# Slot lists from step functions instead of one-hots, with the first weight splits moved and four pad blocks

**Profiler page.** How to read it: one execution, slowest core, us unless ns; L and a number is a source line. 1 busy time by engine, 2 the same in 40 slices (tenths; PEclk the granted TensorE clock), 3 DMA queues, 4 the chain that set the end, 5 groups by cost and what they waited for, 6 DMA issues and landing times. The chain is left out here.

```text
span 1590.8 us, 26542 instructions
## 1 busy us (share of the span) xinstructions
PE 1453.5 (91%) x6469; PEld 1081.1 (68%) x6470; DVE 1157.2 (73%) x2083; ACT 923.7 (58%) x1402; POOL 1061.8 (67%) x655
## 2 busy tenths in 40 slices
PE   7999978999999999999977459989999999998995
PEld 3444455676666666666645138878888988887895
DVE  5777788788888888888878895656566666665653
ACT  5766687667666666766647474444444554444442
POOL 2222178899999999999940525666666676666674
PEclk9999889999999999999998659999999999999998
DMA  8232256889898899989879306899888998988875
GB/s 302 82 120 96 107 150 152 165 180 229 187 194 199 201 191 195 222 183 196 177 155 341 101 20 165 183 199 194 194 195 189 209 202 197 197 195 187 198 137 101
DMA packets 105040, 281.91 MB, mean 177 GB/s; under 512 B 16241, under 2 KB 18450, under 8 KB 93714
## 3 DMA queue, kind: packets, MB, share of 16 engines
q0 software_dynamic: 43520, 155.57, 49.7%
q1 hardware_dynamic: 58946, 121.09, 25.3%
q10 hardware_dynamic: 2512, 4.52, 0.8%
HBM read 151.87 MB, written 133.46 MB: 179 GB/s over the span
## 5 line engine op out<-in xcount | busy, mean ns | idle before, releaser
L1138 POOL TENSOR_TENSOR B_E<-B_dtu,B_BC 128x512 f32<-128x512 f32 (+3 forms) x121 | 307.2, 2614 | 18.3 <-DMA B_BC<-bc_d 18.3
L2052 POOL DMA_INDIRECT out_x<-D_y,D_rows x144 | 236.3, 1641 | 81.3 <-issue 42.9
L871 ACT ACTIVATE bank<-B_dtv,negA 128x512 f32<-128x512 f32 x256 | 173.2, 688 | 159.8 <-DVE B_E L1006 96.7
L1006 DVE TENSOR_TENSOR_SCAN B_E<-bank,B_E 128x512 f32<-128x512 f32 x192 | 230.1, 1213 | 44.2 <-ACT bank L871 37.6
L1144 POOL TENSOR_TENSOR B_E<-B_E,B_BC 128x1536 f32<-128x1536 f32 x64 | 231.1, 3611 | 31.3 <-DVE B_E L1006 25.6
L2017 POOL DMA_INDIRECT D_rows<-rows_d,D_source x144 | 157.3, 1092 | 135.4 <-DMA out_x<-D_y,D_rows 66.0
L788 PE MATMUL bank<-B_Wd,B_inter 128*128 128x512 f32 x512 | 229.1, 601 | 9.0 <-DVE X L993 5.2
L1881 ACT ACTIVATE D_xT_hi<-bank 128x512 fp32r<-128x512 f32 x147 | 87.7, 596 | 227.2 <-PE bank L1790 226.9
L1801 PE MATMUL bank<-W_gu_hi,D_xT_hi 128*128 x584 | 201.9, 346 | 16.7 <-ACT D_xT_hi L1881 16.7
L1943 DVE TENSOR_TENSOR D_xT_lo<-bank,D_xT_hi 128x512 fp32r<-128x512 f32 x147 | 101.3, 689 | 136.8 <-ACT D_xT_hi L1881 128.3
L1802 PE MATMUL bank<-W_gu_lo,D_xT_hi 128*128 x584 | 198.9, 341 | 0.0
(11 more groups left out here) (317 smaller groups left out, 3300.1 us busy)
## 6 DMA issues: line engine op xcount, KB each, us to landing
y_d<-B_E POOLq DMA_DIRECT2D x64, 1024.0 KB, 10.5
B_BC<-bc_d SPq DMA_DIRECT2D x128, 256.0 KB, 6.3
W_raw_gu<-in_wgu SPq DMA_DIRECT2D x64, 384.0 KB
W_raw_d<-in_wd SPq DMA_DIRECT2D x64, 256.0 KB
X<-in_x SPq DMA_DIRECT2D x4, 1024.0 KB, 8.9
y_d<-A_du SPq DMA_DIRECT2D x4, 1024.0 KB, 4.0
dt_d<-A_dtv SPq DMA_DIRECT2D x4, 1024.0 KB, 4.0
dtu_d<-A_dtu SPq DMA_DIRECT2D x4, 1024.0 KB, 4.5
```

What stands on the lines that cost most here:

```text
L871: act.activation(dA[m % 2][:, :], dtv[:, c, :], ACT.Exp, scale=negA[:, c, n:n + 1]).then_inc(dA_done, 1)
L1006: v.tensor_tensor_scan(state, dA[m % 2][:, :], E[:, s % NR, c, :], 0.0, ALU.mult, ALU.add).then_inc(s_done, 1)
L1138: g.tensor_tensor(E[:, s % NR, c:end, :], dtu[:, at:at + end - c, :], spread(BC[op % NBC][:, :], end - c), ALU.mult).then_inc(dbu_done, 1)
L2052: g.indirect_dma_start(a["out"], bass.IndirectOffsetOnAxis(ap=rows[i][:, ROW - 1:ROW].bitcast(U32), axis=0), ysb[:, i, :], None, compute_o ...
```

**Old kernel.**

- time, median of 3: 1587.22 us (1585.77 to 1589.38)
- profiled execution: its own time, its span: 1592.58 us, 1590.8 us
- TensorE, VectorE, ScalarE, GpSimd busy: 91%, 73%, 58%, 67% of the span
- TensorE clock granted, mean: 0.952
- block C in the timeline: 830 to 947 us

**Computes.**

```python
x = x + _L1_xattn_ref(ctx_1024, _layernorm(x), ...)      # scan; ends in y * silu(z)
# _L1_ffn_ref on _layernorm(x): 2048 tokens, 32 experts, top 8
routing_weights = jax.nn.softmax(x2d @ gate_kernel, axis=-1)
routing_weights, selected_experts = jax.lax.top_k(routing_weights, TOP_K)
routing_weights = routing_weights / jnp.sum(routing_weights, axis=-1, keepdims=True)
# every token goes through its 8 experts (512 -> 2 x 192, silu(w0) * w1, 192 -> 512),
# and the 8 results are summed with these weights
```

**Change tried.**

- The tile one-hots become steps. ScalarE makes six of the eight columns with one `Sign` each (before: four, by `Abs` and a joint `Relu`), VectorE two with one `is_ge` (before: four, with two operations). The token number moves to `hot_s`, as a second operation of each of its eight comparisons (token + 1 for the six columns of Sign, whose step is 2 high, and twice that for the other two). The matmuls have 170 columns instead of 168, and at the end differences of neighbouring columns are taken.
- The split of expert 0 is made earlier (its load, the copies on ScalarE and the subtraction on GpSimd); the subtraction for expert 1 goes from GpSimd in block C to VectorE at the start of block D.
- The inverse root of the last batch's variance comes from a bit trick and three Newton steps on VectorE instead of ScalarE's Sqrt and a reciprocal.
- There are four blocks of pad rows, taken by tiles in turn, and padding tiles no longer set DRAIN. The pad block of the output is stored four times over. The other half of DRAIN (neighbouring tiles whose token ranges meet) stays.
- In block D VectorE's first `turn_lo` stands before the arithmetic for DRAIN.

```diff
@@ sync
+            W.load(sp, 0, 0)
             for dst, name in consts:
...
             load_y(3)
-            W.load(sp, 0, 0)
...
-            sp.dma_start(out[NT * P:NT * P + P, :], pad[:, 0:D]).then_inc(stored, 16)
+            sp.dma_start(out[NB * L:NB * L + PADS * P, :].rearrange("(t p) n -> p t n", p=P), blank).then_inc(stored, 16)
...
@@ gpsimd
+            W.clear(g, 0).then_inc(W.cleared, 1)
...
-            split(0)
-            split(1)
+            g.wait_ge(W.gu_hi_done, 1)
+            g.wait_ge(x2_done, LT + 1)
+            g.tensor_tensor(W.slot(W.gu_lo, 0), W.slot(W.raw_gu, 0), W.slot(W.gu_hi, 0), ALU.subtract).then_inc(W.gu_split, 1)
+            g.wait_ge(W.d_hi_done, 1)
+            g.wait_ge(x2_done, 2 * LT + 1)
+            g.tensor_tensor(W.slot(W.d_lo, 0), W.slot(W.raw_d, 0), W.slot(W.d_hi, 0), ALU.subtract).then_inc(W.d_split, 1)
...
-            step(g.tensor_scalar(meta[:, DRAIN, :], ev, float(NE), None, ALU.is_ge))
+            step(g.tensor_scalar(meta[:, DRAIN, :], ev, 0.0, None, ALU.mult))
@@ vector
-            W.clear(v, 0).then_inc(W.cleared, 1)
+            v.wait_ge(stats, 3)
...
+            def closer():
+                step(v.scalar_tensor_tensor(out=part[:, :], in0=guess[:, :], scalar=1.0, in1=guess[:, :], op0=ALU.mult, op1=ALU.mult))
+                step(v.scalar_tensor_tensor(out=part[:, :], in0=part[:, :], scalar=-0.5, in1=rstd[:, :], op0=ALU.mult, op1=ALU.mult))
+                step(v.scalar_tensor_tensor(out=guess[:, :], in0=part[:, :], scalar=1.5, in1=guess[:, :], op0=ALU.add, op1=ALU.mult))
...
+            step(v.tensor_scalar(seed, rstd[:, :].bitcast(I32), 1, None, ALU.logical_shift_right))
+            step(v.tensor_scalar(seed, seed, -1.0, RSQRT_SEED, ALU.mult, ALU.add))
+            closer()
+            closer()
             gate(0)
+            closer()
...
-                    i = v.tensor_scalar(hot_s[t % 2][:, k, :], iota_s[:, :], sf[:, j:j + 1], None, ALU.is_equal)
+                    i = v.tensor_scalar(hot_s[t % 2][:, k, :], iota_s[:, :], sf[:, j:j + 1], tok[:, int(k < HOT_V), t:t + 1], ALU.is_equal, ALU.mult)
                     if k < HOT_V:
-                        v.tensor_scalar(hot_t[t % 2][:, k, :], iota_t[:, :], tf[:, j:j + 1], tok1[:, t:t + 1], ALU.is_equal, ALU.mult)
+                        v.tensor_scalar(hot_t[t % 2][:, k, :], iota_t[:, :], tf[:, j:j + 1], None, ALU.is_ge)
...
-            step(v.tensor_scalar(padded[:, :], bank[4][:, 0:NMETA], 0.0, padv[:, 0:1], ALU.is_equal, ALU.mult))
-            v.scalar_tensor_tensor(out=idx_all[:, :], in0=padded[:, :], scalar=-1.0, in1=bank[4][:, 0:NMETA], op0=ALU.add, op1=ALU.add)
+            step(v.tensor_copy(padded[:, :], bank[4][:, 0:NMETA]))
+            step(v.tensor_tensor(twice[:, :], bank[4][:, 1:NMETA + 1], padded[:, :], ALU.subtract))
+            v.tensor_scalar(halves, twice[:, :], 0.5, -1.0, ALU.mult, ALU.add)
+            step(v.scalar_tensor_tensor(out=padded[:, :], in0=twice[:, :], scalar=0.0, in1=padm[:, :], op0=ALU.is_equal, op1=ALU.mult))
+            v.tensor_tensor(idx_all[:, :], halves, padded[:, :], ALU.add)
@@ scalar
-            act.wait_ge(stats, 3)
-            act.activation(rstd[:, :], rstd[:, :], ACT.Sqrt).then_inc(root, 1)
...
             silu(3)
+            split(0)
...
-            split(0)
             split(1)
...
+                if t >= 2:
+                    act.wait_ge(hot_used, t - 1)
                 for k in range(HOT_V, TOPK):
                     j = t * TOPK + k
-                    i = act.activation(apart[t % 2][:, k - HOT_V, :], iota_t[:, :], ACT.Abs, bias=neg_tf[:, j:j + 1])
-                i.then_inc(apart_done, 1)
...
-                act.activation(hot_t[t % 2][:, HOT_V:TOPK, :], apart[t % 2], ACT.Relu, bias=tok1[:, t:t + 1], scale=neg_tok1[:, t:t + 1]).then_inc(hot_a_done, 1)
+                    i = act.activation(hot_t[t % 2][:, k, :], iota_t[:, :], ACT.Sign, bias=neg_tf[:, j:j + 1])
+                i.then_inc(hot_a_done, 1)
@@ block D, vector
             v.tensor_copy(tokens[:, :], idx_all[:, :]).then_inc(tokens_done, 1)
+            v.tensor_tensor(W.gu_lo[:, 1, :], W.raw_gu[:, 1, :], W.gu_hi[:, 1, :], ALU.subtract).then_inc(W.gu_split, 1)
+            v.tensor_tensor(W.d_lo[:, 1, :], W.raw_d[:, 1, :], W.d_hi[:, 1, :], ALU.subtract).then_inc(W.d_split, 1)
...
+            turn_lo(0, 0)
             W.clear(v, 2).then_inc(W.cleared, 1)
```

More of the change, by code:

```diff
@@ L47 @@
 NMETA = NTILE + UNROLL
+NSTEP = NMETA + 2
+PADS = 4
 NSLOT, NRAW = 4, 2
@@ L59 @@
 SECOND = 1 << SECOND_BITS
+RSQRT_SEED = float(0x5F3759DF)
 CODE_GO, CODE_GU, GU_BITS = CODE_SHARE, 2 * CODE_SHARE, CODE_BITS + 1
@@ L111, in build @@
     bc_d = dram("bc_d", (NB, 2 * NS, L))
-    rows_d = dram("rows_d", (NB * L + P, ROW))
+    rows_d = dram("rows_d", (NB * L + PADS * P, ROW))
     coef_d = dram("coef_d", (NSEL, 3, INTER))
@@ L1185, in block_c @@
         y = [t[:, 0:LT * L].rearrange("p (t l) -> p t l", t=LT) for t in spare]
-        HOT_END = LT * L + TOPK * NMETA // 2
+        HOT_END = LT * L + TOPK * NSTEP // 2
         hot_t = [t[:, LT * L:HOT_END].bitcast(F16).rearrange("p (k n) -> p k n", k=TOPK) for t in spare]
@@ L1192, in block_c @@
         row = [sb(f"row{i}", [P, LT, D]) for i in range(2)]
-        share = sb("share", [P, NT, NE + 1])
+        share = sb("share", [P, NT + PADS, NE + 1])
         gk, hT = sb("gk", [P, KC, NE]), sb("hT", [P, LT, D])
         before, ones, ones_f = sb("before", [P, P], F16), sb("ones", [P, P], F16), sb("ones_f", [P, NE])
-        pad, tok1, padv, tok_id = sb("pad", [P, ROW]), sb("tok1", [P, NT]), sb("padv", [P, 1]), sb("tok_id", [P, NT + 1], I32)
-        iota_s, iota_t = sb("iota_s", [P, P], F16), sb("iota_t", [P, NMETA], F16)
+        pad, tok, padm, tok_id = sb("pad", [P, D]), sb("tok", [P, 2, NT]), sb("padm", [P, NMETA]), sb("tok_id", [P, NT + PADS], I32)
+        neg_tf, twice = sb("neg_tf", [P, NT * TOPK]), sb("twice", [P, NMETA])
+        guess, part = sb("guess", [P, LT]), sb("part", [P, LT])
+        iota_s, iota_t = sb("iota_s", [P, P], F16), sb("iota_t", [P, NSTEP], F16)
         lg, ex, pr, rest = (sb(n, [P, LT, NE]) for n in ("logit", "expo", "prob", "rest"))
@@ L1206, in block_c @@
         hot_s = [sb(f"hot_s{i}", [P, TOPK, P], F16) for i in range(2)]
-        HOT_V = TOPK // 2
-        apart, neg_tf = [t[:, 0:TOPK - HOT_V, 0:NMETA] for t in z[0:2]], z[0][:, 0, L - NT * TOPK:L]
-        padded, neg_tok1 = sb("padded", [P, NMETA]), sb("neg_tok1", [P, NT])
+        HOT_V = 2
+        padded = sb("padded", [P, NMETA])
         ends_c, need_c = sb("ends_c", [NE, 1]), sb("need_c", [NE, 1])
         lgT = sb("lgT", [NE, L])
-        ld_tok, ids_done, lgT_done = sem("ld_tok"), sem("ids_done"), sem("lgT_done")
-        slots_done, apart_done, hot_a_done = sem("slots_done"), sem("apart_done"), sem("hot_a_done")
+        ids_done, lgT_done = sem("ids_done"), sem("lgT_done")
+        slots_done, hot_a_done = sem("slots_done"), sem("hot_a_done")
         ld_y, ld_c = [sem(f"ld_y{i}") for i in range(2)], sem("ld_c")
-        stats, root, z_done, g0_done, g_done, yT_ps, x2_done = (sem(n) for n in ("stats", "root", "z_done", "g0_done", "g_done", "yT_ps", "x2_done"))
+        stats, z_done, g0_done, g_done, yT_ps, x2_done = (sem(n) for n in ("stats", "z_done", "g0_done", "g_done", "yT_ps", "x2_done"))
         ln_step, ln_var, ln_rooted, ln_done, row_done, h_ps, h_sb, lgT_ps, lg_ps = (
@@ L1227, in block_c @@
         out = a["out"]
-        consts = ((gk[:, :, :], "gk"), (before[:, :], "before"), (ones[:, :], "ones"), (ones_f[:, :], "ones_f"), (pad[:, :], "pad"), (tok1[:, :], "tok1"),
-                  (padv[:, :], "padv"), (iota_s[:, :], "iota_s"), (iota_t[:, :], "iota_t"), (tau, "tau"), (tau0, "tau0"))
+        blank = pad[:, :].rearrange("p (o n) -> p o n", o=1).broadcast_to([P, PADS, D])
+        consts = ((gk[:, :, :], "gk"), (before[:, :], "before"), (ones[:, :], "ones"), (ones_f[:, :], "ones_f"), (pad[:, :], "pad"), (tok[:, :, :], "tok"),
+                  (padm[:, :], "padm"), (tok_id[:, :], "tok_id"), (iota_s[:, :], "iota_s"), (iota_t[:, :], "iota_t"), (tau, "tau"), (tau0, "tau0"))
         @block.sync
@@ L1250, in _ @@
             load_y(1)
+            W.load(sp, 0, 0)
             for dst, name in consts:
                 sp.dma_start(dst, a[name]).then_inc(ld_c, 16)
-            sp.dma_start(tok_id[:, :], a["tok_id"]).then_inc(ld_tok, 16)
             sp.wait_ge(g0_done, 1)
@@ L1271, in _ @@
             store_rows(3)
-            sp.wait_ge(ids_done, 2)
-            sp.dma_start(rows_d[NT * P:NT * P + P, :], pad[:, :]).then_inc(stored, 16)
+            sp.dma_start(rows_d[NB * L:NB * L + PADS * P, 0:D].rearrange("(t p) n -> p t n", p=P), blank).then_inc(stored, 16)
+            sp.wait_ge(ids_done, 1)
+            sp.dma_start(rows_d[NB * L:NB * L + PADS * P, D:ROW].rearrange("(t p) n -> p t n", p=P), share[:, NT:NT + PADS, :]).then_inc(stored, 16)
             for b in range(NB):
                 store_share(b)
```

(69 more changed lines are left out.)

**Outcome.** Run time went down by 0.68%.

The changed kernel takes 1579.78 us (median of 20 runs, 1571.48 to 1586.16); the kernel before, run beside it, 1591.26 us. The ratio is 0.9932, 95% interval 0.9914 to 0.9951: faster by 11.5 us (7.8 to 13.7). The profiled execution took 1581.82 us, its span 1580.0 us. Single executions of either kernel spread over 15 to 20 us, so the share of each part is read from stretches of the traces, and the times of the runs serve as a check.

A forecast was written before the change was run, and what follows sets the result against it. The prediction took one VectorE chain to bound the routing stage, with TensorE mostly waiting. Its terms, 8.5 - 3 + 5 - 1 + 3, gave about 12.5 us and 1574.5 us, 8 times in 10 between 1568 and 1583.

The forecast's parts named there:

- The splits leave the ranking chain: Routing stage, last batch's ranking on VectorE: moving both experts' splits takes off about 7 us, the following shift some 1.5 more.
- About 2 us back where the earlier split meets the gate products: Gate products in the routing stage: expert 0's split, made earlier, meets them and costs about 2 us.
- Up to 1 us back where expert 1's split meets the first gathers: Behind the routing stage: expert 1's split, now on VectorE, meets the first gathers and costs up to 1 us.
- The slot lists save about 5 us: Slot lists, 16 token tiles: 2.0 us a tile, 0.3 us less on each, about 5 us in all.
- The differences at the end cost about 1 us: End of the slot lists: taking differences costs about 1 us.
- The inverse root is neutral: Routing stage, inverse root: arithmetic replaces table loads, with no net effect on the time.
- Padding tiles save about 3 us at the end: Kernel's end: padding tiles no longer wait for earlier stores; the last store waited 2.98 us, so about 3 us saved.
- The loop carries the gain to the end: Expert loop: depends on no fixed time, so it should carry the sum, about 12.5 us, to the end.

**Why the prediction was right.**

The forecast was 12.5 us faster; measured were 11.5 us (7.8 to 13.7), ratio 0.9932. (The forecast time, 1574.5 us, started from 1587.22 us; beside the changed kernel the kernel before took 1591.26.) **The main cause is the one it named first: the subtractions for the first two experts' weights no longer run on GpSimd beside the ranking of the last batch, and that stretch is 9.2 us shorter.** With those splits put back alone, the kernel took 1584.13 us (ratio 0.9966) and three VectorE operations, 0.81 us together, took 8 us again. But as the change places the splits, 5.6 us of this came back elsewhere, so counted net the second cause, the end, gave more: 5.8 us against 3.6. With the DRAIN flag of padding tiles put back alone the kernel took 1582.78 us (0.9961) and its last store came 5.6 us later. The slot lists, which give the change its name, are worth 0.5 to 0.8 us. Term by term, in the two traces:

- *The splits leave the ranking chain: about 8.5 us.* From the last comparison to the first one-hot 16.81 us became 7.63: 9.2 us. The mechanism was right. VectorE's operations end when GpSimd's end, within 0.2 us, while a reduction from SBUF in the same stretch took its usual 0.29 us. The Trainium skill (SBUF — State Buffer, section "SBUF: two separate sides") describes this: VectorE and GpSimd share a pair of ports as an exclusive lock, which a VectorE operation needs in a two-port mode, or with two SBUF inputs against a GpSimd operation that reads SBUF, and the loser blocks for the whole instruction. The trace agrees: 2.80 us for an operation of 0.23.
- *About 2 us back where the earlier split meets the gate products.* This term was mis-sized: 5.0 us. The meeting itself cost what was said, 3.93 and 2.94 us instead of 2.28, together 2.3 us. The step that failed took moving the load as free. Expert 0's weights went into SyncE's queue ahead of the constants, and the load of the third y, behind them, was issued 6.8 us after it could have been; the product waited 2.50 us. With the weights loaded after that y the kernel took 1582.63 us (0.9944): the product no longer waited, but the wait moved to ScalarE, whose copies stood ahead of the first inverse root (4.08 us lost there). With the copies moved behind the root as well, the kernel took 1573.67 us (0.9899), and the early stretch was 0.56 us longer than in the kernel before instead of 5.0. So nearly all of the 5 us was a price of where the early split stood, not of making it early.
- *Up to 1 us back where expert 1's split meets the first gathers.* 0.56 us between the two traces, and 1.06 us against the changed kernel with the splits put back alone (4.67 us to the first transpose instead of 5.73). The half microsecond between these two may be the earlier `turn_lo`, which the forecast gave no term; no run separates it.
- *The slot lists save about 5 us.* This term failed: 1.67 us. The prediction took 0.3 us off a tile, from ScalarE's 2.35 us or VectorE's 2.23 to 2.0. But VectorE releases every tile, every 2.23 us before and 2.13 us after, and it gained little, since a comparison with a second operation and its own per-partition scalar is dearer than one with a single scalar: the eight comparisons took a median of 303 ns instead of 261, the two that stayed 255 instead of 332. ScalarE's saving, 2.35 to 2.07 us, was off the path.
- *The differences at the end cost about 1 us.* 0.84 us. With the one-hots put back alone, this and the term before it came to 0.5 us together.
- *The inverse root is neutral.* ScalarE loads two tables fewer in block C (three instead of five); it then waits 4.85 us for VectorE before it can write the first rows, so nothing came of it. It cost nothing either: the 0.56 us of the kernel with the moved copies hold its arithmetic too.
- *Padding tiles save about 3 us at the end.* 5.8 us: the last store's 2.98 us was taken as the whole, but in the last round of the kernel before, the last three stores started 5.6 and 5.9 us apart while ScalarE delivered every 3.9 us, so each put off the next: they followed their copies by 3.6, 5.3 and 7.2 us.
- *The loop carries the gain to the end.* Nothing speaks against it, but single traces cannot show it to a few us: the loop took 617.8 to 626.3 us in the six traces of the new loop and 622.2 in the one of before, and its time goes with none of the parts that were altered.

The sum of the stretches is 10.2 us. The early part and the slot lists came out 6 us worse than forecast, the chain and the end 3.5 us better; that the total is so near is partly luck.

**What to carry to other kernels.**

Look on a critical VectorE chain for operations that last far longer than their like, and see whether they end together with one of GpSimd; here taking GpSimd's work out of that stretch gave 9.2 us, and making the slot lists' own operations shorter 1.7. Beside a wait of VectorE's, as in the kernel with the moved copies, such work cost almost nothing. When a load is moved ahead, go through what stands behind it in the same queue and in front of which in-order engine its consumer stands: here a move that was right cost 5 us until the load and the consumer were both placed where nothing waited. Before an engine is relieved, read which one releases the consumer; a second operation with its own per-partition scalar is not free (303 ns instead of 261).

**What the runs showed of the hardware.**

- A DMA issue on SyncE, usually 0.3 to 0.5 us, took 4.73 us when two loads of y (1 MB each), four of weights (1.25 MB together) and seven constants had been queued just before. In the two other kernels with the weights ahead of the constants the same issue took 3.21 us (and the next one 2.77) and 5.79 us; in the four without, 0.36 to 0.45 us. What holds it is not shown. No operation waited on it by name; it shows only in the queue's own rows.
- VectorE, float16, 128 columns: 261 ns with one operation and per-partition scalar, 303 ns with two of each; 168 columns with two 332 ns, 170 columns with one 255 ns. Sign on ScalarE took 421 ns for 170 columns, as Abs did for 168 (419 ns), and no table was loaded for it.
- TensorE's clock after the idle stretches of block C differed from kernel to kernel at the same place: the last 16 transposes of z took 1.97 us at a granted 1.00, 3.49 us where the clock was 0.57 over those 4 us, that is mostly at the lower of its levels, and 3.68 us at 0.50. TensorE's idle time just before does not tell them apart: 1.30 us ahead of the 1.97 us, 1.34 us ahead of the 3.49. With the logits behind them this moves block C by some 1.5 to 2.3 us, in one of the kernels (1.6 us) without any change in the code up to there.
